# A two-layer relational graph network: eight 16-bit places per register load, eight PSUM banks in turn, and centring moved to ScalarE

## The chip, the cores and the metric

The kernel runs on one core of one Trainium2 chip. Its time is the device time of one execution in microseconds (us), from the median of several runs. The engines are named as the profile names them: PE is TensorE (PEld its weight loads, PEldq its sequencer), DVE is VectorE, ACT is ScalarE, POOL is GpSimd and SP is SyncE. PSUM has eight banks of 128 partitions by 512 fp32 words.

## The reference, cut to what matters

```python
def _rgcn_layer(x, src, dst, edge_type, w_rel, root, bias):
    xs = x[src]
    seg = dst * NUM_REL + edge_type                    # NUM_REL = 10
    sums = segment_sum(xs, seg); cnt = segment_sum(ones, seg)
    mean = (sums / maximum(cnt, 1)).reshape(N, NUM_REL, -1)
    return einsum('nrd,rdo->no', mean, w_rel) + x @ root + bias

h = maximum(_layernorm(x), 0.0)                        # N = 50000 rows of C = 128
edge_type = argmax(edge_attr_42[:, 16:-16], axis=1)    # E = 25000 edges, sorted by dst
h1 = relu(_rgcn_layer(h, src, dst, edge_type, w_rel1, root1, b1))
return x + _rgcn_layer(h1, src, dst, edge_type, w_rel2, root2, b2)
```

## The kernel before

Everything is fp32 in rows of C = 128. There are five stages, and each engine has one program written out in order, with semaphores between the engines.

**Sorting** (to about 134 us). Each edge gets its relation and a slot, so that 128 slots in a row (a tile) have one relation.

**Items of layer 1** (about 134 to 502 us). 49 items are groups of 1024 node rows, 26 are groups of 1024 gathered slots (an item is a flag and a number in `ITEMS1`, the flag true for slots). For item n, DVE takes the statistics (`stats`, `means`), subtracts the mean in place (`centre`) and later takes the reciprocal deviation (`scales`). PE turns the rows (`turn1`, L1161), ACT applies relu on the way out of PSUM (`turned`, L1051), PE multiplies with the root or the relation's weights (`product`, L1175), and ACT scales the result (`away`, L1066; eight instructions of 128x128 for each item). The slots' rows are gathered by POOL, one indirect DMA of 128 rows for each tile (L566), into a ring of four groups of eight tiles, `eg`. The slots' products go to DRAM (`slots1`), the nodes' stay in SBUF (`acc`, 30 groups) or wait in DRAM.

**Adds of layer 1** (506 to 1085 us). The slots' products are added to the nodes in order of dst. The edges in that order make NT = 196 tiles of 128, the nodes NB = 391 blocks of 128; a walk over both has 586 steps, and each step is one matmul of a one-hot matrix (DVE, L987) with a tile in `eg`, accumulated into a block of PSUM. POOL gathers the tiles again from `slots1` into the ring `eg`. Four steps are a quad (147), three quads a unit (49). Both the tile's place in `eg` and the block's place in PSUM depend on the data, so PE's sequencer works them out in registers: `tile_at` has one 32-bit word for each quad with four 5-bit tile places, and for each step the tile's address is cut out by shift and mask, and the block's place follows by subtracting it from the step's number. At the start of a unit PE loads two more registers, how many groups must be in `eg` and how many banks must be ready, and waits for both.

The sums stand in four PSUM banks, four blocks each: `G[m % 4]` for bank m of 98. ACT copies a bank's old values in (`cleared`, L1099), PE adds, ACT copies it out (`summed`, L1109). Bank i + 4 is copied in just behind bank i's copy out. The other four banks (`Td`, `Md`) belong to the items. SP stores each finished group of 1024 rows and brings back groups that wait in DRAM.

**Items of layer 2** (1085 to 1391 us) and **adds of layer 2** (1404 to 1995 us, the walk backwards) have the same form, without statistics.

Of the kernel before, what the change touches and what calls it, by code (L numbers as in the profile page):

```python
# [4 lines left out]
F32, I32, BF16 = mybir.dt.float32, mybir.dt.int32, mybir.dt.bfloat16  # L5
# [42 lines left out]
X_RING = 5  # L48
SORT_RING = 8
# [94 lines left out]
def build(nc, x, src, dst, attr, w_rel1, root1, b1, w_rel2, root2, b2, out):  # L144
    ctx = ExitStack()
    with ctx:
# [98 lines left out]
        tile_at = sb("tile_at", [1, QUADS], I32)  # L245
# [7 lines left out]
        sd, rs = sb("sd", [P, 4, K]), sb("rs", [P, 4, K])  # L253

        ps = [ctx.enter_context(nc.psum_tensor(f"bank{n}", [P, HC], F32)) for n in range(4)]
        Td, Md = ps[0:2], ps[2:4]
        sums = ctx.enter_context(nc.psum_tensor("sums", [P, 4 * HC], F32))
        G = [sums[:, q * HC:(q + 1) * HC] for q in range(4)]

        S = {}  # L260
        for name in ("attr_in attr_in2 ids_in rows_in edge_in consts_in made pads_set rank_in offs lanes "
# [3 lines left out]
                     "mean centred std par run_in bits dve_own pool_own act_own pe_ticks pool_ticks act_ticks").split():  # L265
# [381 lines left out]
        def _(dve):  # L647
# [121 lines left out]
            def centre(n):  # L769

                dve.wait_ge(S["mean"], n + 1)
                V.tensor_tensor(rows_of(n), rows_of(n), mv[:, n % 4, :, 0].unsqueeze(2).to_broadcast([P, K, C]),
                                ALU.subtract).then_inc(S["centred"], 1)
# [122 lines left out]
            def step_places():  # L896

                o = slice(0, 1)
                quads = lambda v: v[o].rearrange("p (q k) -> p q k", k=4)
# [5 lines left out]
                a, c = quads(row_a), quads(row_c)  # L905
                own.done(V.scalar_tensor_tensor(c[:, :, 0], c[:, :, 1], 32.0, c[:, :, 0], ALU.mult, ALU.add))
                own.done(V.scalar_tensor_tensor(c[:, :, 0], c[:, :, 2], 1024.0, c[:, :, 0], ALU.mult, ALU.add))
                own.done(V.scalar_tensor_tensor(tile_at[:, :], c[:, :, 3], 32768.0, c[:, :, 0], ALU.mult, ALU.add))
                V.tensor_scalar(tile_at[:, :], tile_at[:, :], 7, None, ALU.logical_shift_left)
# [121 lines left out]
        def _(act):  # L1031
# [52 lines left out]
            def cleared(layer, i):  # L1084
# [13 lines left out]
                wait(act, S["summed"][layer], i - 3)  # L1098
                A.activation(G[m % 4], four_blocks(m), ACT.Copy).then_inc(S["clear"][layer], 1)  # L1099

            def summed(layer, i, word):
# [7 lines left out]
                A.activation(four_blocks(m), G[m % 4], ACT.Copy).then_inc(S["summed"][layer], 1)  # L1109
                return word  # L1110

            def sums_of(layer):
                for i in range(4):
                    cleared(layer, i)
                word = None
                for i in range(BANKS):
                    word = summed(layer, i, word)
                    cleared(layer, i + 4)

            act.wait_ge(S["tables"], 1)  # L1120
            act.wait_ge(S["bits"], 1)
# [18 lines left out]
        def _(pe):  # L1140
# [38 lines left out]
            def turn1(n):  # L1179
                if n >= len(ITEMS1):  # L1180
                    return
                pe.wait_ge(S["centred"], n + 1)
# [80 lines left out]

            pe.wait_ge(S["tables"], 1)
            for q in range(4):
                ins = T.matmul(G[q], ident[:, :], w_all[:, 0:HC], start=True, stop=True)
            ins.then_inc(S["bits"], 1)


            def adds(layer, q):
# [17 lines left out]
                ins.then_inc(S["added"][layer], 1)  # L1290

            for q in range(QUADS):
                adds(0, q)

# [29 lines left out]

            for q in range(QUADS):
                adds(1, q)
# [24 lines left out]
```

## Time and profile before

| | |
|---|---|
| median of 3 runs | 2000.85 us (1997.25 to 2000.97) |
| the profiled execution | 2001.48 us, its span 1999.7 us |
| busy: PE, DVE, POOL, ACT | 1438.5, 918.7, 845.6, 656.4 us |
| granted TensorE clock, mean | 0.666 |
| largest group | L1288, the adds' matmuls, 844.0 us |

The profile is that of one execution, so sums are made against its 2001.48 us. A granted clock of 1.00 is 2.4 GHz, 0.50 is 1.2 GHz. An fp32 matmul shows as two records on PE, so a quad of four matmuls is "x8" in a row. PE's register instructions are listed with PEldq and are not counted as busy. An idle time put down to "issue" is one in which the engine waited for nothing that the profile shows.

### The profile page before, as it was taken

To read this page: it belongs to the slowest core of one execution; us is meant where nothing else is said; L and a number is where in the kernel's file an instruction comes from. 1 tells how busy PE (TensorE), PEld (TensorE's weight loads), DVE (VectorE), ACT (ScalarE), POOL (GpSimd) and SP (SyncE) were. 2 spreads that over 40 slices of the span, in tenths; PEclk is the share of its full clock that TensorE was granted. 3 is DMA by queue.
4 is the path that set the end of the run, shared out by engine and by line. 5 is a ranking of instruction groups with operands and counts; after the bars stand their busy time and mean duration, and the time that the engine had idled before them with its cause. 6 is when DMAs were issued, how large, how long until landed. Compare 5 with 4: busy or idle time off the path is not lost.

```text
span 1999.7 us, 32617 instructions
## 1 busy us (share of the span) xinstructions
PE 1438.5 (72%) x6382; PEld 1119.1 (56%) x6382; DVE 918.7 (46%) x3215; ACT 656.4 (33%) x1565; POOL 845.6 (42%) x810
## 2 busy tenths in 40 slices
PE   0786678778777777777776888776677766676676
PEld 0556568667454555455555887776445544444444
DVE  7989999678222222222222565444222222222222
ACT  0776469669222112211121333222121112111111
POOL 1228878773433243333301777770723333333310
PEclk9987789889555555555555999888555555555555
DMA  6014568553233332221113667895334332222211
GB/s 173 1 38 141 162 206 265 158 156 104 89 106 117 116 112 67 65 75 64 64 48 95 189 207 219 274 322 193 104 113 121 93 110 74 64 64 64 64 53 53
DMA packets 211335, 240.03 MB, mean 120 GB/s; under 512 B 19119, under 2 KB 173161, under 8 KB 210921
## 3 DMA queue, kind: packets, MB, share of 16 engines
q1 hardware_dynamic: 185832, 185.99, 29.2%
q0 software_dynamic: 25344, 51.96, 10.2%
q8 instruction: 95, 1.56, 0.3%
q14 instruction: 64, 0.52, 0.1%
HBM read 139.20 MB, written 98.68 MB: 119 GB/s over the span
## 4 chain that ended last, share of the span: by engine, by line
PE 50%; issue 16%; POOL 15%; DVE 8%; DMA 4%; ACT 4%; SPq 1%; ACTq 0%; DVEq 0%; POOLq 0%
PE sums L1288 42%; POOL eg L566 15%; PE sums L1153 3%; DMA xr<-pre 3%; PE bank L1175 3%; DVE one_hot L987 2%; ACT sums L1099 2%; ACT acc L1109 2%; DVE st L759 1%; PE bank L1161 1%; SPq L385 1%; DMA eg<-in_x,src_all 1%; DVE mv L766 1%; DVE eg L736 0%; ACT acc L1066 0%
## 5 line engine op out<-in xcount | busy, mean ns | idle before, releaser
L1288 PE MATMUL sums<-eg,one_hot 128*128 x2344 | 844.0, 498 | 342.2 <-issue 200.4
L1288 PEld LDWEIGHTS sums<-eg,one_hot 128*128 128x128 f32 x2344 | 587.2, 311 | 599.4 <-issue 586.2
L987 DVE TENSOR_SCALAR one_hot<-n_no,near,inv 128x128 f32<-128x128 f32 x1172 | 327.7, 349 | 848.8 <-PE sums L1288 848.8
L566 POOL DMA_INDIRECT eg<-slots,place x392 | 373.7, 953 | 745.0 <-PE sums L1288 560.6
L1175 PE MATMUL bank<-w_all,dT 128*128 128x128 f32 (+1 forms) x2400 | 369.8, 309 | 90.7 <-ACT acc L1066 35.0
L1109 ACT ACTIVATE acc<-sums 128x512 f32<-128x512 f32 x196 | 117.0, 597 | 938.6 <-PE sums L1288 938.6
L1175 PEld LDWEIGHTS bank<-w_all,dT 128*128 128x128 f32 x2400 | 336.2, 210 | 120.1 <-issue 106.9
L566 POOL DMA_INDIRECT eg<-in_x,src_all x200 | 251.2, 1256 | 132.2 <-DVE src_all L742 70.8
L566 POOL DMA_INDIRECT eg<-pre,src_pre x200 | 201.4, 1007 | 141.2 <-DMA pre<-acc 80.5
L1129 ACT ACTIVATE dT<-bank,b1c 128x512 f32<-128x512 f32 x150 | 96.1, 684 | 202.8 <-PE bank L1161 201.3
L1099 ACT ACTIVATE sums<-acc 128x512 f32<-128x512 f32 x196 | 117.4, 601 | 23.4 <-issue 2.3
L1066 ACT ACTIVATE outr<-bank,rs 128x128 f32<-128x128 f32 x360 | 100.6, 394 | 10.1 <-PE bank L1175 8.5
L1161 PE MATMUL bank<-w_all,xr 128*128 128x128 f32 x544 | 81.2, 299 | 27.4 <-DMA xr<-pre 20.6
L1038 ACT ACTIVATE eg<-acc 128x209 bf16<-128x209 f32 x196 | 71.7, 457 | 58.3 <-DVE acc L725 44.6
L1153 PE MATMUL sums<-eg 128*128 128x209 bf16 (+1 forms) x392 | 72.0, 324 | 24.7 <-DVE eg L737 21.0
L1051 ACT ACTIVATE dT<-bank 128x512 f32<-128x512 f32 x150 | 86.2, 659 | 3.4 <-PE bank L1161 3.2
L1161 PEld LDWEIGHTS bank<-w_all,xr 128*128 128x128 f32 x544 | 69.6, 155 | 30.3 <-DMA xr<-pre 22.3
L759 DVE BATCH_NORM_STATS2 st<-xr 128x6 f32<-128x128 f32 x392 | 80.2, 278 | 0.0
L1161 PE MATMUL bank<-w_all,eg 128*128 128x128 f32 x416 | 59.4, 290 | 23.3 <-DMA eg<-pre,src_pre 23.3
L1153 PEld LDWEIGHTS sums<-eg 128*128 128x128 bf16 (+1 forms) x392 | 49.1, 148 | 47.3 <-DVE eg L737 26.7
L1001 DVE TENSOR_TENSOR xr<-xr,w_all 128x1024 f32<-128x1024 f32 x49 | 59.7, 1218 | 17.7 <-DMA xr<-in_x 17.6
L1066 ACT ACTIVATE acc<-bank,rs 128x128 f32<-128x128 f32 x240 | 65.8, 408 | 1.7 <-PE bank L1175 1.6
(196 smaller groups left out, 687.9 us busy)
## 6 DMA issues: line engine op xcount, KB each, us to landing
xr<-in_x SPq DMA_DIRECT2D x96, 512.0 KB
slots<-outr SPq DMA_DIRECT2D x52, 512.0 KB, 3.2
pre<-acc SPq DMA_DIRECT2D x49, 512.0 KB, 2.8
out_rows<-acc SPq DMA_DIRECT2D x48, 512.0 KB, 3.3
pre<-outr SPq DMA_DIRECT2D x19, 512.0 KB, 3.7
acc<-pre SPq DMA_DIRECT2D x19, 512.0 KB, 4.2
xr<-pre SPq DMA_DIRECT2D x19, 512.0 KB, 7.8
spill<-outr SPq DMA_DIRECT2D x19, 512.0 KB
```

The source lines that it names most:

```text
L566: pool.indirect_dma_start(eg[:, e % 4, k, :], None, table, bass.IndirectOffsetOnAxis(ap=rows[:, K * e + k:K * e + k + 1], axis=0)).then_in ...
L759: ins = V.bn_stats(st[:, k, :], rows_of(n)[:, k, :])
L987: ins = V.tensor_scalar(one_hot[:, b, :], n_no[:, :], near[:, step:step + 1], inv[:, step:step + 1], ALU.is_equal, ALU.mult)
L1051: A.activation(dT[:, n % 2, h * HC:(h + 1) * HC], Td[h][:, :], ACT.Relu).then_inc(S["hT"][h], 1)
L1066: ins = A.activation(to[:, HT * h + k, :], Md[h][:, k * C:(k + 1) * C], ACT.Copy, scale=rs[:, n % 4, HT * h + k:HT * h + k + 1])
L1099: A.activation(G[m % 4], four_blocks(m), ACT.Copy).then_inc(S["clear"][layer], 1)
L1109: A.activation(four_blocks(m), G[m % 4], ACT.Copy).then_inc(S["summed"][layer], 1)
L1129: A.activation(dT[:, n % 2, h * HC:(h + 1) * HC], Td[h][:, :], ACT.Relu, bias=b1c[:, :]).then_inc(S["hT2"][h], 1)
L1153: ins = T.matmul(G[0][:, 0:TILES + 1], lanes, sort_tiles(j), start=j == 0 and v == 0, stop=j == J - 1 and v == len(planes) - 1)
L1161: ins = T.transpose(Td[h][:, k * P:(k + 1) * P], rows[:, HT * h + k, :], ident[:, :])
L1175: ins = T.matmul(Md[h][:, k * C:(k + 1) * C], dT[:, n % 2, (HT * h + k) * P:(HT * h + k + 1) * P], weights, start=True, stop=True)
L1288: ins = T.matmul(sums[:, bass.ds(to, C)], one_hot[:, b, :], eg_flat[:, bass.ds(at, C)], start=False, stop=False, skip_group_check=True)
```

## The change

Three things are changed.

1. **Places.** `step_at` holds two 16-bit integers for each step, the tile's place in `eg` and the block's place in PSUM, both ready as element offsets. One register load takes the eight integers of a quad into eight registers, without the run-time bounds check. For each matmul one fused register instruction makes both addresses.
2. **Banks.** All eight PSUM banks are one tensor `sums`, and both stages use it: the items bank 0 to 3 (and bank 4 to 7 for small things), the adds all eight in turn (`RING = 8`), so that bank i + 8 is copied in behind bank i's copy out. Therefore PE waits for all items to have left the banks before each adds stage, touches all eight banks with a 512-column matmul (eight of them, once for each layer; before four, once), and ACT's first copies in wait for that. Before the second items PE waits for all 98 banks to have been copied out.
3. **Centring.** For slots, DVE no longer subtracts the mean. It negates the means (`nm`, 8 numbers for each partition), and ACT does relu(x + nm) with eight instructions of 128x128. Nodes are centred by DVE as before.

```diff
-        tile_at = sb("tile_at", [1, QUADS], I32)
+        step_at = sb("step_at", [1, STEPS, 2], I16)
...
-        ps = [ctx.enter_context(nc.psum_tensor(f"bank{n}", [P, HC], F32)) for n in range(4)]
-        Td, Md = ps[0:2], ps[2:4]
-        sums = ctx.enter_context(nc.psum_tensor("sums", [P, 4 * HC], F32))
-        G = [sums[:, q * HC:(q + 1) * HC] for q in range(4)]
+        sums = ctx.enter_context(nc.psum_tensor("sums", [P, RING * HC], F32))
+        bank = [sums[:, q * HC:(q + 1) * HC] for q in range(RING)]
+        Td, Md, G = bank[0:2], bank[2:4], bank[4:8]
...
                 dve.wait_ge(S["mean"], n + 1)
+                if ITEMS1[n][0]:
+                    V.tensor_scalar(nm[:, n % 4, :], mv[:, n % 4, :, 0], -1.0, None, ALU.mult).then_inc(S["negated"], 1)
+                    return
...
+            def centre(n):
+                if n >= len(ITEMS1) or not ITEMS1[n][0]:
+                    return
+                act.wait_ge(S["negated"], n - nth_nodes(ITEMS1, n) + 1)
+                for k in range(K):
+                    ins = A.activation(rows_of(n)[:, k, :], rows_of(n)[:, k, :], ACT.Relu, bias=nm[:, n % 4, k:k + 1])
+                ins.then_inc(S["shifted"], 1)
...
                 turned(n)
                 deviations(n + 2)
+                centre(n + 2)
                 if n >= 1:
                     away(n - 1)
...
-                wait(act, S["summed"][layer], i - 3)
-                A.activation(G[m % 4], four_blocks(m), ACT.Copy).then_inc(S["clear"][layer], 1)
+                wait(act, S["summed"][layer], i - RING + 1)
+                A.activation(bank[m % RING], four_blocks(m), ACT.Copy).then_inc(S["clear"][layer], 1)
...
-            for q in range(4):
-                ins = T.matmul(G[q], ident[:, :], w_all[:, 0:HC], start=True, stop=True)
-            ins.then_inc(S["bits"], 1)
+            def added_to(turned, left, n):
+                for h in range(2):
+                    pe.wait_ge(S[turned][h], n)
+                    pe.wait_ge(S[left][h], n)
+                for q in range(RING):
+                    ins = T.matmul(bank[q], ident[:, :], w_all[:, 0:HC], start=True, stop=True)
+                ins.then_inc(S["bits"], 1)
...
-                word = pe.value_load(tile_at[0:1, sq:sq + 1], min_val=0, max_val=(1 << 27) - 1)
+                _, at = nc.values_load_multi_w_load_instructions(
+                    step_at[0:1, 4 * sq:4 * sq + 4, :].rearrange("p s v -> p (s v)"), engines=[mybir.EngineType.PE],
+                    min_val=0, max_val=(4 * RING - 1) * C, skip_runtime_bounds_check_because="places modulo 32")
                 pe.wait_ge(S["hot"][layer], q + 1)
                 for k, b, step in quad_steps(layer, q):
-                    at = (word >> (5 * (k if layer == 0 else 3 - k))) & (31 * C)
-                    to = ((step % 16 + 32) * C - at) & (15 * C)
-                    ins = T.matmul(sums[:, bass.ds(to, C)], one_hot[:, b, :], eg_flat[:, bass.ds(at, C)],
+                    v = 2 * (step % 4)
+                    ins = T.matmul(sums[:, bass.ds(at[v + 1], C)], one_hot[:, b, :], eg_flat[:, bass.ds(at[v], C)],
                                    start=False, stop=False, skip_group_check=True)
...
+            pe.wait_ge(S["summed"][0], BANKS)
```

PE, start of the adds of layer 1 and of their first quad, before (L1277, L1278 load the unit's two registers, L1283 the quad's word; ISA is a fused register instruction or a bounds check):

```order
L1268 MATMUL sums<-w_all 128x512 [waits tables]
L1268 MATMUL sums<-w_all 128x512 x3
L1277 TENSOR_LOAD need_up
L1277 ISA x2
L1278 TENSOR_LOAD clear_up
L1278 ISA x2
L1283 TENSOR_LOAD tile_at [waits ready0,clear0]
L1283 ISA x2
L1288 REGISTER_ALU [waits hot0]
L1288 ISA
L1288 REGISTER_ALU x2
L1288 ISA
```

The same place now (L1296, L1297 the unit's registers, L1302 the quad's eight, L1308 the matmuls):

```order
L1287 MATMUL sums<-w_all 128x512 [waits hT1,evac0,evac1,hT0,tables]
L1287 MATMUL sums<-w_all 128x512 x7
L1296 TENSOR_LOAD need_up
L1296 ISA x2
L1297 TENSOR_LOAD clear_up
L1297 ISA x2
L1302 TENSOR_LOAD step_at [waits ready0,clear0]
L1308 ISA [waits hot0]
L1308 MATMUL sums<-eg,one_hot 128x128
L1308 ISA
L1308 MATMUL sums<-eg,one_hot 128x128
```

The two instructions behind the quad's load are gone, and between two matmuls one instruction stands where there were six (with a register move that this list leaves out, seven).

ACT, one round of the items of layer 1, before (dT is the turned item, sd the deviation, L1066 the copy out):

```order
L1045 ACTIVATE sd<-mv,eps 128x8 [waits par,mean]
L1066 ACTIVATE outr<-bank,rs 128x128 [waits M0,par]
L1066 ACTIVATE outr<-bank,rs 128x128 x3
L1066 ACTIVATE outr<-bank,rs 128x128 [waits M1]
L1066 ACTIVATE outr<-bank,rs 128x128 x3
```

Now, where item n + 2 is one of slots (L1078 is the new centring):

```order
L1048 ACTIVATE sd<-mv,eps 128x8 [waits par,mean]
L1078 ACTIVATE eg<-eg,nm 128x128 [waits negated]
L1078 ACTIVATE eg<-eg,nm 128x128 x7
L1069 ACTIVATE outr<-sums,rs 128x128 [waits M0,par]
L1069 ACTIVATE outr<-sums,rs 128x128 x3
```

Eight instructions are put in between an item's deviation and the copy out of the item three places earlier.

## Rows read from the trace of the kernel before

**Rows 1.** Windows of the two adds: us, then each engine's busy us, PEclk, DMA share, GB/s

```profile
505.00:1085.00 580.00, 429.41 (x1175) 293.80 (x1176) 160.38 (x574) 114.86 (x193) 168.02 (x178) 0.50 0.25 82
1403.00:1999.00 596.00, 414.80 (x1172) 293.90 (x1172) 161.41 (x576) 115.05 (x192) 179.34 (x190) 0.50 0.29 82
```

**Rows 2.** Timeline of PE in the adds: start, us, group, idle before and its releaser

```profile
577.46 2.89 PE L1288 MATMUL sums<-eg,one_hot 128*128 x8 [2.06 <-ACT sums L1099]
580.83 2.90 PE L1288 MATMUL sums<-eg,one_hot 128*128 x8 [0.47 <-issue]
...
589.45 0.58 PE L1288 MATMUL sums<-eg,one_hot 128*128 x1 [2.19 <-ACT sums L1099]
```

**Rows 3.** Instructions of the adds on PE: ns min/median/max, first and last start

```profile
L1288 PEldq ALU_OP  x4394: 32/36/48, 505.6 to 1994.3; - x200
L1288 PEldq FUSED_REGOPS  x2344: 37/37/47, 505.7 to 1994.4; - x196
L1288 PE MATMUL sums<-eg,one_hot x2344: 275/423/578, 506.2 to 1994.9; 128*128 x196
L1288 PEldq MOVE  x1172: 29/29/33, 505.8 to 1994.1; - x196
...
L1283 PEldq TENSOR_LOAD <-tile_at x294: 294/302/912, 505.0 to 1990.8; - x147
...
L1277 PEldq FUSED_REGOPS  x98: 151/151/151, 499.1 to 1982.7; - x98
...
L121 PEldq EVENT_SEMAPHORE  x196: 51/51/51, 500.0 to 1983.9; - x196
```

**Rows 4.** PE in the items: turns, one slots' product, its register instructions, one window

```profile
141.58 1.97 PE L1161 MATMUL bank<-w_all,xr 128*128 128x128 f32 x8 [1.46 <-DVE xr L772]
...
139.60:143.00 3.40, 1.94 (x10) 1.54 (x9) 3.34 (x17) 1.27 (x3) 2.79 (x3) 0.50 0.64 178
...
459.60 1.04 PE L1161 MATMUL bank<-w_all,xr 128*128 128x128 f32 x8
461.41 2.80 PE L1175 MATMUL bank<-w_all,dT 128*128 x16 [0.77 <-issue]
...
L1175 PEldq ALU_OP  x728: 32/36/42, 167.6 to 1390.1; - x182
L1175 PEldq FUSED_REGOPS  x416: 46/55/70, 167.7 to 1390.2; - x139
```

**Rows 5.** Waits of PE for ACT's copies in, first adds, then second adds

```profile
PE sums L1288 <- ACT sums L1099: 99.5, 47, 3.1
...
PE sums L1288 <- ACT sums L1099: 24.2, 11, 2.3
```

**Rows 6.** POOL's gathers for the adds: timeline of their starts, and all of them

```profile
479.29 0.94 POOL L566 DMA_INDIRECT eg<-slots,place  x1 [32.39 <-DMA slots<-outr]
...
1395.02 0.94 POOL L566 DMA_INDIRECT eg<-slots,place  x1 [43.88 <-DMA slots<-outr]
1396.27 0.94 POOL L566 DMA_INDIRECT eg<-slots,place  x1 [0.31 <-issue]
...
L566 POOL DMA_INDIRECT eg<-slots,place x392: 938/944/1947, 479.3 to 1907.3; - x196
```

**Rows 7.** Start of each adds stage on PE

```profile
499.48 3.60 PE L1268 MATMUL sums<-w_all 128*128 128x512 f32 x8
...
1403.83 0.57 PE L1288 MATMUL sums<-eg,one_hot 128*128 x1 [13.02 <-issue]
```

**Rows 8.** Items of layer 1: ACT's copies out, its wait for the statistics, a subtraction and a gather

```profile
L1066 ACT ACTIVATE outr<-bank,rs 128x128 f32<-128x128 f32 x335 | 93.4, 393 | 9.4 <-PE bank L1175 8.0
...
ACT sd L1045 <- DVE mv L766: 76.9, 27, 12.3
...
214.97 1.23 DVE L772 TENSOR_TENSOR xr<-xr,mv 128x1024 f32<-128x1024 f32 x1
...
215.07 1.94 POOL L566 DMA_INDIRECT eg<-in_x,src_all  x1 [0.30 <-issue]
```

More of the change, by code:

```diff
@@ L3 @@
 from contextlib import ExitStack, nullcontext
-F32, I32, BF16 = mybir.dt.float32, mybir.dt.int32, mybir.dt.bfloat16
+F32, I32, I16, BF16 = mybir.dt.float32, mybir.dt.int32, mybir.dt.int16, mybir.dt.bfloat16
 ALU, ACT, AX = mybir.AluOpType, mybir.ActivationFunctionType, mybir.AxisListType
@@ L48 @@
 X_RING = 5
+RING = 8
 SORT_RING = 8
@@ L252, in build @@
         mv = sb("mv", [P, 4, K, 2])
-        sd, rs = sb("sd", [P, 4, K]), sb("rs", [P, 4, K])
-        ps = [ctx.enter_context(nc.psum_tensor(f"bank{n}", [P, HC], F32)) for n in range(4)]
-        Td, Md = ps[0:2], ps[2:4]
-        sums = ctx.enter_context(nc.psum_tensor("sums", [P, 4 * HC], F32))
-        G = [sums[:, q * HC:(q + 1) * HC] for q in range(4)]
+        sd, rs, nm = sb("sd", [P, 4, K]), sb("rs", [P, 4, K]), sb("nm", [P, 4, K])
+        sums = ctx.enter_context(nc.psum_tensor("sums", [P, RING * HC], F32))
+        bank = [sums[:, q * HC:(q + 1) * HC] for q in range(RING)]
+        Td, Md, G = bank[0:2], bank[2:4], bank[4:8]
         S = {}
@@ L264, in build @@
                      "ends_T count_mm tables rels_made last_in "
-                     "mean centred std par run_in bits dve_own pool_own act_own pe_ticks pool_ticks act_ticks").split():
+                     "mean centred shifted negated std par run_in bits dve_own pool_own act_own pe_ticks pool_ticks act_ticks").split():
             S[name] = sem(name)
@@ L898, in step_places @@
                 o = slice(0, 1)
-                quads = lambda v: v[o].rearrange("p (q k) -> p q k", k=4)
                 units = lambda v: v[o].rearrange("p (u n) -> p u n", n=12)
@@ L904, in step_places @@
                 own.done(V.tensor_copy(row_c[o], row_b[o]))
[L905 to L909, printed above, removed]
+                V.tensor_scalar(step_at[:, :, 0], row_c[o], float(C), None, ALU.mult)
+                own.done(V.tensor_copy(row_b[o], b_of[o]))
+                own.done(V.tensor_scalar(row_b[o], row_b[o], 4 * RING - 1, None, ALU.bitwise_and))
+                own.done(V.tensor_copy(row_c[o], row_b[o]))
+                V.tensor_scalar(step_at[:, :, 1], row_c[o], float(C), None, ALU.mult)
                 V.tensor_copy(need_up[:, :], units(row_a)[:, :, 11])
@@ L1108, in summed @@
                 alone(act, S["act_ticks"])
-                A.activation(four_blocks(m), G[m % 4], ACT.Copy).then_inc(S["summed"][layer], 1)
+                A.activation(four_blocks(m), bank[m % RING], ACT.Copy).then_inc(S["summed"][layer], 1)
                 return word
             def sums_of(layer):
-                for i in range(4):
+                act.wait_ge(S["bits"], layer + 1)
+                for i in range(RING):
                     cleared(layer, i)
@@ L1117, in sums_of @@
                     word = summed(layer, i, word)
-                    cleared(layer, i + 4)
+                    cleared(layer, i + RING)
             act.wait_ge(S["tables"], 1)
-            act.wait_ge(S["bits"], 1)
             sums_of(0)
@@ L1181, in turn1 @@
                     return
-                pe.wait_ge(S["centred"], n + 1)
+                d = nth_nodes(ITEMS1, n)
+                if ITEMS1[n][0]:
+                    pe.wait_ge(S["shifted"], n - d + 1)
+                else:
+                    pe.wait_ge(S["centred"], d + 1)
                 for h in range(2):
@@ L1262, in _ @@
             items1(SWITCH[6] + 1, len(ITEMS1))
-            pe.wait_ge(S["tables"], 1)
-            for q in range(4):
-                ins = T.matmul(G[q], ident[:, :], w_all[:, 0:HC], start=True, stop=True)
-            ins.then_inc(S["bits"], 1)
+            def added_to(turned, left, n):
[5 more added lines that the diff above has]
+                ins.then_inc(S["bits"], 1)
             def adds(layer, q):
@@ L1323, in _ @@
                 times2(n)
+            added_to("hT2", "evac2", len(ITEMS2))
             for q in range(QUADS):
```

2 lines of the change are left out of this document (added).

## The prediction, made before the changed kernel ran

> **What bounds the kernel now.** I read the windows by stage first, then PE's timeline inside a stage, then the sequencer's instructions, and last the queue of whoever would be late next. The two adds stages take 580 and 596 us of a span of 1999.7, so they are more than half of it [rows 1]. In neither is anybody but PE near its limit: of 580 us DVE is busy 160, ACT 115, POOL 168, and the DMA share is 0.25. PE is busy 429, but at a granted clock of 0.50, 1.2 GHz, all the way.
>
> Is PE's array the limit? A quad of four matmuls runs 2.90 us, 0.73 for each matmul, and the next quad starts 0.47 later on "issue" [rows 2]. In the items the array shows its own pace. A turn of four matmuls (8 records) takes 1.97 us at a granted clock of 0.50; less the last record's own 0.42 to 0.45 that is 0.22 for a record, 0.44 for a matmul. The same at the higher clock takes 1.04, by the same sum 0.22 for a matmul [rows 4]. So the array could do a matmul in 0.44 even at 1.2 GHz, and gets one every 0.73. Between them stand register instructions: 4394 ALU, 2344 fused and 1172 moves for 1172 matmuls, 6.75 for each [rows 3]. The slots' product in the items is a second point for their price: eight matmuls in 2.80 us, 0.35 each, with 728 ALU and 416 fused for 416 matmuls, 2.75 each [rows 4]. The difference, 0.375 us over 4.0 instructions, gives 0.094 us for a register instruction, though each is recorded at only 0.03 to 0.04, and leaves 0.09 for sending a matmul itself. PE is bound by its sequencer.
>
> A unit of three quads takes 11.99 us from start to start (577.46 to 589.45), and its last gap is 2.19, put down to ACT's copy in [rows 2]. These waits are 99.5 us in the first adds and 24.2 in the second [rows 5].
>
> **The change part by part.** *Places.* For each matmul 6.75 register instructions become one. By the prices above the sequencer then needs 0.09 + 0.09 = 0.18 us for a matmul, 0.74 for a quad. Before it stands the load of the quad. One register costs 0.302 [rows 3] and about 0.06 of hand-over. The trace has no load of eight values, and that is the open price here. From below it is 0.30, as if eight came as one; from above 8 x 0.302 = 2.42, as if each were a load. I take 0.30, since the one row that there is is a single TENSOR_LOAD instruction, and so is the new one; both ends stay for the range. A quad is then 0.36 + 0.74 = 1.10. A unit has, besides its three quads, two loads, two fused checks of 0.15 and two small instructions, and two events of 0.05 [rows 3]: 1.04 recorded plus eight hand-overs of 0.06, 1.5. A unit costs the sequencer 3.3 + 1.5 = 4.8 us, where it costs 11.8 now.
>
> The Trainium skill (Runtime: NRT & Kernel Launch, section on instruction fetch mechanics) speaks against this: TENSOR_LOAD costs about 200 ns a register even in bulk. No row here has more than one register; its single load agrees loosely, at 302. By that rule, which it gives for loads from HBM, eight registers would be an estimated 0.30 + 7 x 0.20 = 1.70 us, a unit 9.0 and the kernel about 1717.
>
> *What is late next.* POOL starts a gather every 1.25 us (1395.02, 1396.27) when it does not wait [rows 6]. A layer has 196, so 245 us, or 5.0 for each of 49 units. That is as much as the sequencer's 4.8. DVE's 160 and ACT's 115 us for a layer [rows 1] fit below. The array needs 12 x 0.22 = 2.6 at the higher clock and 12 x 0.44 = 5.3 at 1.2 GHz. The granted clock was 0.50 through both stages, with the array fed 0.44 in every 0.98 us. In the new version it would be fed nearly without a gap at 1.2 GHz, as in the items, where the clock rises. I expect 2.4 GHz for most of it.
>
> *First adds.* POOL starts at 479.29 [rows 6]; 479 + 245 = 724, and behind the last tiles' landing some twelve matmuls, about 732. PE starts at 506.2 [rows 3] now. Four touching matmuls take 3.60 [rows 7], eight take 7.2, so it starts at 510, and 510 + 49 x 4.8 = 745. The later one counts: the stage ends at 745 instead of 1085, minus 340.
>
> *Second adds.* POOL starts at 1395.0, gives 1640, and here the last group is a full one, 24 matmuls, two units: about 1653. PE starts at 1403.8 [rows 7], since the eight touching matmuls lie in the 13 us in which it waits for the first tiles; it alone would be done at 1639. So 1653 instead of 1995, minus 342.
>
> *Banks.* The waits of 99.5 and 24.2 us are inside these sums. With eight banks the copy in is four banks further ahead than PE needs, and ACT's two copies of 0.6 for each bank fit in 2.4 us of walk. That second items now wait for all 98 banks costs nothing: its gathers wait for the last store anyway.
>
> *Centring.* 26 items take a subtraction of 1.23 off DVE, 32 us, and put eight ACT instructions on. By L1066, 93.4 us for 335, 0.28 each [rows 8], that is 26 x 8 x 0.28 = 58 us more on ACT. ACT now waits 76.9 us for statistics in this stage [rows 8], and that idle time is the cover. DVE's relief also shortens gathers: one beside the subtraction took 1.94 where others take 0.94 [rows 6, 8]. If two in three of the 26 do so, POOL wins 17. From both sides: minus 20 (POOL's and DVE's relief come through, ACT has room) to plus 58 (no cover). I take 0, for the late part of the stage leaves ACT little room, while the early part leaves much.
>
> The Trainium skill (GPSIMD Engine Reference, 1. Specifications) says that POOL shares SBUF interfaces with VectorE and is disturbed by DVE instructions with two SBUF inputs. The subtraction is one, and the long gather beside it agrees. By it the denser one-hots, with one such input, would cost POOL nothing; in a 2-port mode they would. The median gather of 0.944 us in the adds shows no such cost.
>
> Sum: 2001.5 - 340 - 342 + 0 = 1320 us. The profiled run stands 0.6 above the median, so this is also the forecast for the median.
>
> **The rivals.** *Each value of a load costs.* For it: no row excludes it, and a load is a round trip that the sequencer sits out. Against it: the load is one instruction. Midway between the bounds, 1.36 us, a unit is 4.8 + 3 x 1.06 = 8.0 us, 391 a layer; the stages end at 901 and 1795: 1617 us. At 2.42 it is 11.2, 547 and 1929. With 0.75 it is 6.15, 301 and 1437. The page above belongs to this rival.
>
> *The clock stays at 1.2 GHz.* The array then sets 5.3 a unit, 260 a layer, ends at 770 and 1664: 1355 us. For it: 0.50 throughout both stages now. Against it: it was low with much less fed to the array.
>
> *ACT becomes the bound of the first items.* Without cover the 58 us come on top: 1378. For it: ACT also copies out of PSUM, and PE waits for that. Against it: 76.9 us of waiting.
>
> *It does not do what it says.* If matmuls with run-time addresses cost 0.73 for another reason than the register instructions, only ACT's waits go: 2001.5 - 124 = 1878. Against it: the product at 0.35.
>
> *Slower.* The place is the quad's load. If eight values come as eight loads with their hand-overs, 8 x 0.36 = 2.88 us, a unit is 12.5, 614 us a layer, and the stages end at 1124 and 2018. With ACT's 58 us uncovered that is 2001 + 39 + 23 + 58 = 2121. It decides from a load of about 2.46 us on, where 98 units of 11.3 have won just the 58 us and the later start. That is at the upper bound, so it needs both.
>
> **How the numbers follow.** Forecast 0.50, a price for each value 0.29, low clock 0.08, ACT 0.07, not as it says 0.02, slower 0.04. The likeliest time is 1320; its own range is 1285 (POOL's relief in the items, shorter units) to 1440 (a load of 0.75). For 8 in 10 I go up to 1720, a load of 1.7, which leaves out a third of the second case's 0.29, the last two, and a little below. A difference of 0.2%, 4 us, is what a measurement can tell. Faster by more has 0.95, within it 0.01, slower by more 0.04.
>
> **What would show it.** The load of the quad at 0.30 to 0.40 us: right; at 1.3 or more: the second case. In the adds quads at 1.1 to 1.6 us from start to start, a granted clock near 1.00, POOL busy three quarters of the stage with almost no wait for PE, no wait of PE for ACT's copy in, and each stage 235 to 260 us. In the items ACT at over 0.9 in the second half and the end still within 15 us of 502. If the stages take 250 and the clock is 0.50, the third case holds; if they take over 300, the load's or a register instruction's price was wrong.

## The result, and the profile after

| | before | after |
|---|---|---|
| median | 2000.85 us | 1826.0 us (1823.91 to 1826.61, 3 runs) |
| span of the profiled execution | 1999.7 | 1824.9 |
| granted TensorE clock, mean | 0.666 | 0.718 |

The ratio is 0.9129, 95% interval 0.9108 to 0.915. The kernel became faster by 175 us where 681 were forecast, and 1826 lies outside the range of 1285 to 1720.

The windows by stage of the changed kernel answer to [rows 1]; the one in the middle is the second items.

```profile
502.00:994.00 492.00, 287.24 (x1179) 248.18 (x1180) 160.64 (x574) 114.97 (x194) 164.45 (x174) 0.58 0.28 95
994.00:1311.00 317.00, 256.40 (x1811) 234.78 (x1809) 162.01 (x209) 97.71 (x154) 212.38 (x205) 0.92 0.74 231
1311.00:1822.00 511.00, 297.54 (x1172) 255.81 (x1172) 162.87 (x576) 114.92 (x193) 181.07 (x192) 0.52 0.33 94
```

The stages, from PE's first matmul of the adds to its last, take 488 us (504.0 to 992.4) and 506 us (1314.7 to 1820.4), where 235 to 260 each were forecast. PE is busy for less than 0.6 of them, DVE, ACT and POOL for at most 0.36, and the clock is still low. So no engine of the row is the bound, and PE's sequencer is the suspect again, which the windows do not count. Its instructions, the view of [rows 3] (ns min/median/max, first and last start):

```profile
L1302 PEldq TENSOR_LOAD <-step_at x294: 1914/1925/3422, 501.9 to 1815.2; - x147
...
L1308 PEldq FUSED_REGOPS  x1172: 55/55/65, 503.9 to 1818.7; - x196
L1308 PE MATMUL sums<-eg,one_hot x2344: 274/421/578, 504.0 to 1820.0; 128*128 x196
```

The register instructions went as forecast: one for a matmul, and the fused instructions of a quad stand 0.133 us apart in the trace, which is less than the 0.18 of the forecast. But the load of eight values takes 1.925 us, not 0.30. PE's timeline shows the two together (the view of [rows 2]), with the stores and loads of groups that SP issues in the same stretch:

```profile
1498.56 2.07 PE L1308 MATMUL sums<-eg,one_hot 128*128 x8 [2.07 <-DVE one_hot L990]
1501.09 2.04 PE L1308 MATMUL sums<-eg,one_hot 128*128 x8 [0.46 <-issue]
1504.95 1.15 PE L1308 MATMUL sums<-eg,one_hot 128*128 x8 [1.82 <-DVE one_hot L990]
1509.10 2.07 PE L1308 MATMUL sums<-eg,one_hot 128*128 x8 [2.99 <-issue]
```

```profile
1501.37 0.38 SPq L501 DMA_DIRECT2D out_rows<-acc  x1
1501.86 0.52 SPq L516 DMA_DIRECT2D acc<-spill  x1
```

```profile
L1302 PEldq TENSOR_LOAD <-step_at x1: 3275/3275/3275, 1501.5 to 1501.5; - x1
...
L1302 PEldq TENSOR_LOAD <-step_at x2: 1922/1924/1926, 1507.0 to 1509.7; - x2
```

The first of these last two rows is the load between the quads of 1501.09 and 1504.95, the second row holds the next two. Two quads are 2.53 apart when the load takes 1.92 (1.92, a hand-over of 0.06, and 4 x 0.133 make 2.51). Of the 147 loads of a stage 48 are more than a tenth longer in the first adds and 57 in the second, and this one, beside the transfers, is 3.28. The mean load is 2.18 us in the first adds and 2.29 in the second. A unit takes 10.04 and 10.36 us on average. Note what the view of idle time says of the third row: "1.82 <-DVE one_hot". The one-hots were the last semaphore to come in the trace, but the load ended at 1504.78, 0.17 before the matmul, so the load was the wait. The same holds in both stages: the one-hots are done later than the load by at most 13 us in all, though 117.4 us are put down to them below.

PE's waits, and the end of the first items (the view of [rows 5] and [rows 7]):

```profile
PE sums L1308 <- issue: 273.5, 223, 5.6
PE sums L1308 <- DVE one_hot L990: 117.4, 63, 2.2
```

```profile
492.88 7.11 PE L1287 MATMUL sums<-w_all 128*128 128x512 f32 x16 [1.38 <-ACT acc L1069]
504.01 1.22 PE L1308 MATMUL sums<-eg,one_hot 128*128 x4 [4.02 <-ACT sums L1111]
```

The eight touching matmuls take 7.1 us, as forecast (7.2). They start 6.6 us earlier than the four before [rows 7], although they now wait until all items have left the banks, which the four did not. The items themselves end 8.2 us earlier: ACT's last copy out ended at 500.9 before and ends at 492.7 now.

### The profile page after: what moved, and what is told of

It is laid out like the page before. It is cut to its first block, busy times and chain, and to the rows that moved or that the text cites. A ratio compares the mean times of both kernels' runs of the same rounds, so it can differ in the third digit from the quotient of the medians.

```text
span 1824.9 us, 25553 instructions
## 1 busy us (share of the span) xinstructions
PE 1188.8 (65%) x6406; PEld 1036.1 (57%) x6406; DVE 895.4 (49%) x3216; ACT 710.1 (39%) x1773; POOL 824.4 (45%) x810
## 4 chain that ended last, share of the span: by engine, by line
PE 35%; issue 16%; POOL 8%; DVE 5%; DMA 4%; ACT 4%; SPq 0%; ACTq 0%; DVEq 0%; POOLq 0%
PE sums L1308 32%; POOL eg L567 8%; DVE one_hot L990 5%; DMA xr<-pre 4%; PE sums L1187 2%; ACT sums L1111 2%; ACT acc L1121 2%; PE sums L1173 1%; PE sums L1287 0%; DVE outr L1020 0%; DMA eg<-pre,src_pre 0%; SPq L370 0%; DMA pre<-acc 0%; SPq L484 0%; DMA eg<-slots,place 0%
## 5 line engine op out<-in xcount | busy, mean ns | idle before, releaser
L1308 PE MATMUL sums<-eg,one_hot 128*128 x2344 | 584.0, 428 | 419.9 <-issue 273.5
L1308 PEld LDWEIGHTS sums<-eg,one_hot 128*128 128x128 f32 x2344 | 503.2, 317 | 501.8 <-issue 501.8
L1187 PE MATMUL sums<-w_all,dT 128*128 128x128 f32 (+1 forms) x2400 | 368.9, 308 | 89.9 <-ACT outr L1069 39.5
L1187 PEld LDWEIGHTS sums<-w_all,dT 128*128 128x128 f32 x2400 | 333.4, 207 | 122.0 <-issue 108.5
L1141 ACT ACTIVATE dT<-sums,b1c 128x512 f32<-128x512 f32 x150 | 95.8, 684 | 205.6 <-PE sums L1173 205.4
L1069 ACT ACTIVATE outr<-sums,rs 128x128 f32<-128x128 f32 x360 | 101.8, 444 | 5.5 <-PE sums L1187 5.0
L1173 PE MATMUL sums<-w_all,xr 128*128 128x128 f32 x544 | 79.7, 295 | 25.9 <-DMA xr<-pre 19.1
L1054 ACT ACTIVATE dT<-sums 128x512 f32<-128x512 f32 x150 | 91.6, 735 | 1.5 <-PE sums L1173 1.2
L1173 PEld LDWEIGHTS sums<-w_all,xr 128*128 128x128 f32 x544 | 68.6, 154 | 28.7 <-DMA xr<-pre 20.8
L1069 ACT ACTIVATE acc<-sums,rs 128x128 f32<-128x128 f32 x240 | 69.6, 539 | 2.2 <-PE sums L1187 2.1
```

What stands on the lines that cost most here:

```text
L1054: A.activation(dT[:, n % 2, h * HC:(h + 1) * HC], Td[h][:, :], ACT.Relu).then_inc(S["hT"][h], 1)
L1069: ins = A.activation(to[:, HT * h + k, :], Md[h][:, k * C:(k + 1) * C], ACT.Copy, scale=rs[:, n % 4, HT * h + k:HT * h + k + 1])
L1141: A.activation(dT[:, n % 2, h * HC:(h + 1) * HC], Td[h][:, :], ACT.Relu, bias=b1c[:, :]).then_inc(S["hT2"][h], 1)
L1173: ins = T.transpose(Td[h][:, k * P:(k + 1) * P], rows[:, HT * h + k, :], ident[:, :])
L1187: ins = T.matmul(Md[h][:, k * C:(k + 1) * C], dT[:, n % 2, (HT * h + k) * P:(HT * h + k + 1) * P], weights, start=True, stop=True)
L1308: ins = T.matmul(sums[:, bass.ds(at[v + 1], C)], one_hot[:, b, :], eg_flat[:, bass.ds(at[v], C)], start=False, stop=False, skip_group_chec ...
```

## The experiments

All runs but the last group change the changed kernel; ratios are against the kernel before. Unit and load averages and counts are taken from the traces, over all units or loads of a stage.

**Undoing the load.** `word_per_quad` brings back the word and its arithmetic, with eight banks and ACT's centring kept.

```diff
-                _, at = nc.values_load_multi_w_load_instructions(step_at[0:1, 4 * sq:4 * sq + 4, :]...)
+                word = pe.value_load(tile_at[0:1, sq:sq + 1], min_val=0, max_val=(1 << 27) - 1)
-                    ins = T.matmul(sums[:, bass.ds(at[v + 1], C)], one_hot[:, b, :], eg_flat[:, bass.ds(at[v], C)],
+                    at = (word >> (5 * (k if layer == 0 else 3 - k))) & (31 * C)
+                    to = ((step % 32 + 32) * C - at) & (31 * C)
+                    ins = T.matmul(sums[:, bass.ds(to, C)], one_hot[:, b, :], eg_flat[:, bass.ds(at, C)],
```

> The changed kernel with the places undone: one 32-bit word for a quad again, shifted, masked and subtracted on PE; eight banks and ACT's centring stay. Theory V (each value that a load brings costs its own time, 0.30 us for one and 0.23 for each further): load 0.30, but some six register instructions for each matmul again; quads 3.3 us apart, a unit 11.6, the kernel at 1960. Rival (the places gained little, the banks gained most): units at 10 to 10.4 as in the changed kernel, 1826 to 1880. If the load's long cases (2.7 and 3.1 us, one in three) come from something beside it, one load in three is long here too, but by less.

Measured: 1994.85 us, ratio 0.9975 (0.9959 to 0.999). The 1960 of theory V was missed by 35 us, and the rival's 1880 by more. The register work is therefore worth nearly all of the gain. The miss is in the units: 11.6 us were expected, and they take 11.88 and 12.11, since quads stand 3.42 apart and not 3.3. That is what the kernel before has with four banks (11.88 and 12.12). So eight banks shorten nothing here, and the waits of PE say the same:

```profile
PE sums L1307 <- ACT sums L1111: 125.2, 57, 5.0
```

With eight banks the waits put down to ACT's copies in are as large as with four (99.5 and 24.2 us [rows 5]). So they were no waits for a bank. The gap at a unit's start holds PE's own two loads, their checks and events, and then the quad's load; ACT's semaphore was merely the last one there. Two kernels from further below bear this out. Both have eight banks, and they differ only in how a unit's two counts are loaded and checked; the waits put down to ACT in the first adds are these, `eight_words` first and then `one_gate_load` with its shorter load:

```profile
PE sums L1316 <- ACT sums L1119: 54.1, 34, 2.7
```

```profile
PE sums L1321 <- ACT sums L1124: 27.7, 27, 2.7
```

The forecast took 124 us for these waits in its rival "it does not do what it says"; in this kernel there was nothing to gain.

**Fewer values in a load.** `four_words` has one 32-bit word for each step with both places; `two_words` has two for each quad, four tile places in one and four block places in the other. Both take the places out by division and remainder, in two fused instructions for a matmul.

```diff
+                    step_at[0:1, 4 * sq:4 * sq + 4], engines=[mybir.EngineType.PE], min_val=0, max_val=32 * 31,
...
+                    word = words[step % 4]
+                    at, to = word % 32 * C, word // 32 * C
```

```diff
+                    step_at[0:1, sq, :], engines=[mybir.EngineType.PE], min_val=0, max_val=(1 << 20) - 1,
...
+                    at, to = ((word // 32 ** j if j == 3 else word // 32 ** j % 32 if j else word % 32) * C for word in (tiles, blocks))
```

> The changed kernel with one 32-bit word for each step, tile place and bank place in it: the load brings four values in the same 16 bytes. PE takes them apart by division and remainder, two fused register instructions for a matmul in place of one. Theory V: the load takes 0.30 + 3 x 0.23 = 1.0 us, quads 2.0 apart, a unit 7.6, the kernel at about 1570. Rival B (a load costs by its bytes): the load stays at 1.92, quads 2.9 apart, the kernel at about 1845. A fused instruction with division may cost more than 0.094; at 0.30 it would be 1650 by V.

> The changed kernel with two 32-bit words for a quad, four tile places in one and four bank places in the other, taken apart by division and remainder in two fused register instructions for a matmul: two values, 8 bytes. Theory V: load 0.30 + 0.23 = 0.53 us, quads 1.5 apart, a unit 6.1, the kernel at about 1425; POOL's 5.0 us for a unit and the array's 5.3 at 1.2 GHz are close then. Rival B (by bytes): 0.30 + 4 x 0.135 = 0.84, a unit 7.0, about 1510.

Measured: 1513.41 us for four words (0.7562, 0.7541 to 0.7583), 1639.86 for two (0.8201, 0.8179 to 0.8223). Both theories missed both times (1570 and 1845 for four words, 1425 and 1510 for two); neither had foreseen that four values would be cheaper than two. The loads, four_words first and then two_words:

```profile
L1301 PEldq TENSOR_LOAD <-step_at x294: 327/335/1042, 506.1 to 1508.3; - x147
L1308 PEldq FUSED_REGOPS  x2344: 42/94/177, 506.5 to 1509.9; - x196
```

```profile
L1307 PEldq TENSOR_LOAD <-step_at x294: 529/544/1654, 506.6 to 1623.7; - x147
L1314 PEldq FUSED_REGOPS  x2344: 47/124/212, 507.2 to 1625.9; - x196
```

Four 32-bit values come in 0.335 us, hardly more than one (0.302); two take 0.544, as theory V had it. The rival, a price by bytes, is wrong too, since these 16 bytes cost a sixth of what eight 16-bit values in 16 bytes cost. A matmul with its two fused instructions takes 0.33 us from start to start in four_words and 0.39 in two_words, where the one with product and sum alone takes 0.133. That makes two_words slow (8.16 us a unit in the first adds, 6.1 expected). The clock rose to 0.833 and 0.779.

**The kind alone.** `eight_words` keeps all eight values of a quad and one fused instruction for a matmul, and changes the kind of the integers. The wide table lies in `dT`, which is free during the adds, and DVE fills it at the start of each.

```diff
+                V.tensor_copy(wide_at, step_at[0:1, :, :].rearrange("p s v -> p (s v)")).then_inc(S["widened"], 1)
...
-                    step_at[0:1, 4 * sq:4 * sq + 4, :].rearrange("p s v -> p (s v)"), engines=[mybir.EngineType.PE],
+                    wide_at[:, 8 * sq:8 * sq + 8], engines=[mybir.EngineType.PE],
```

> The changed kernel with its eight places of a quad as 32-bit integers: at the start of each adds stage DVE widens the table of 16-bit places into 32-bit ones (1,176 values on one partition, some 1.5 us, about 3 in all), and the quad's load brings eight of those. Everything else stays, one fused instruction for a matmul. Four 32-bit values took 0.335 us where two took 0.54 and eight 16-bit ones 1.92. Theory K (the kind and grouping decide: whole groups of four 32-bit values come at once): load 0.36 to 0.40, quads 1.0 apart for the sequencer, a unit 4.5; then POOL's gathers (5.0 a unit) or the way from a quad's end over DVE's one-hots to the quad after next are late, units 5.0 to 5.8 and the kernel at 1320 to 1410. Rival N (each register beyond four costs again): 0.335 + 4 x 0.23 = 1.26, quads 1.9, a unit 7.2, the kernel at 1540. Rival V (32-bit values cost as 16-bit ones do): 1826.

Measured: 1406.47 us, ratio 0.7011 (0.6988 to 0.7033), at the upper end of what theory K gave.

```profile
L1310 PEldq TENSOR_LOAD <-dT x294: 585/594/2035, 506.1 to 1404.1; - x147
```

```profile
506.00:788.00 282.00, 192.06 (x1172) 168.30 (x1172) 162.35 (x574) 113.86 (x193) 165.13 (x174) 0.89 0.50 166
1103.00:1406.00 303.00, 199.11 (x1172) 177.50 (x1172) 161.60 (x576) 112.08 (x189) 180.38 (x191) 0.84 0.55 157
```

This is the run that settles the cause. Eight values, the same number, the same single instruction, and 0.594 instead of 1.925: 420 us in the kernel for the kind of an integer. Theory K had the kind right and the price wrong: it gave this load 0.36 to 0.40, and units take 5.76 and 6.22 us where it gave 5.0 to 5.8. The wide table also lies elsewhere, but the place is hardly the reason: the table of `four_words` has as many bytes as that of 16-bit values and is declared at the same place, and its loads are of the cheap kind.

**The law of the load.** `load_shapes` set bare loads behind the last sums.

> The changed kernel with bare loads into PE's registers behind its last sums, four of each kind: 1 to 8 values of 32 bits, 1 to 8 of 16 bits, and four of 32 bits that start 4, 8 and 12 bytes further on. Theory K: 32-bit loads of 4 and 8 take 0.33 to 0.40, those of 2, 3, 5, 6 and 7 have 0.23 for each value outside a group of four; 16-bit ones cost 0.30 + 0.23 for each further value at any count. Rival (the row of 16 aligned bytes is what counts): four 32-bit values from a place off by 4, 8 or 12 bytes are dear, 0.9 to 1.0. The time of the kernel: 1826 and about 40 us more, for 76 loads.

It told nothing of loads: values that nothing used were left out of the program. It is a repeat of the changed kernel, at 1825.3 us. `load_shapes2` uses them:

```diff
+                _, got = nc.values_load_multi_w_load_instructions(v, engines=[mybir.EngineType.PE], min_val=0, max_val=top,
...
+                total = got[0]
+                for one in got[1:]:
+                    total = total + one
+                T.matmul(sums[:, 0:C], one_hot[:, 0, :], eg_flat[:, bass.ds(total & 1023, C)], start=True, stop=True)
```

> The changed kernel with loads into PE's registers behind its last sums, four of each kind, each followed by the sum of its values and one matmul at that address: 1 to 8 values of 32 bits, 1 to 8 of 16 bits, and four of 32 bits that start 4, 8 and 12 bytes further on. (In load_shapes the values were not used, and the loads were not in the program.) Known: one value 0.30, two of 32 bits 0.54, four 0.335, eight 0.59, eight of 16 bits 1.92. Theory K: four 32-bit values come at once for 0.26 to 0.33, values outside a group of four cost 0.23 each: three 0.77, five 0.57, six 0.80, seven 1.03; of 16-bit values each further one costs 0.23 at any count, four of them 1.0. Rival (16 aligned bytes are what counts): four 32-bit values from a place off by 4, 8 or 12 bytes are dearer, 0.6 to 1.0, where K has 0.335.

The loads of a window, four of each kind: 32-bit ones of 1, 2, 3, 4, 5 and 8 values, then 16-bit ones of 4 and 8, and last four 32-bit values that start 4 bytes further on.

```profile
L1355 PEldq TENSOR_LOAD <-clear_up x4: 303/320/944, 1812.1 to 1814.5; - x4
...
L1355 PEldq TENSOR_LOAD <-clear_up x4: 531/532/543, 1815.1 to 1817.8; - x4
...
L1355 PEldq TENSOR_LOAD <-clear_up x4: 764/766/768, 1818.7 to 1822.1; - x4
...
L1355 PEldq TENSOR_LOAD <-clear_up x4: 329/336/339, 1823.3 to 1825.5; - x4
...
L1355 PEldq TENSOR_LOAD <-clear_up x4: 584/588/605, 1826.3 to 1829.4; - x4
...
L1355 PEldq TENSOR_LOAD <-clear_up x4: 588/594/599, 1841.6 to 1844.9; - x4
...
L1355 PEldq TENSOR_LOAD <-step_at x4: 982/984/986, 1856.3 to 1860.5; - x4
...
L1355 PEldq TENSOR_LOAD <-step_at x4: 1915/1916/1917, 1884.8 to 1892.0; - x4
...
L1355 PEldq TENSOR_LOAD <-clear_up x4: 996/1002/1013, 1894.4 to 1898.6; - x4
```

Theory K holds for which counts are cheap: a value by itself adds 0.23, and a group of four 32-bit values costs 0.34 for the first and 0.26 for the second. The rival holds for places: four of them that start 4, 8 or 12 bytes further on take 1.00, as four single values would. Of 16-bit values none comes in a group, at any count from one to eight.

**The long loads.** `small_transfers` lets SP issue the same transfers in the second adds, with an eighth of the bytes. It leaves most of the output unwritten.

```diff
-                sp.dma_start(out[base:base + full * P, :].rearrange("(k p) c -> p k c", p=P), place_of(g)[:, 0:full, :])...
+                sp.dma_start(out[base:base + P, :], place_of(g)[:, 0, :])...
-                sp.dma_start(flat(place_of(g)), held_rows(spill, g))...
+                sp.dma_start(flat(place_of(g))[:, 0:C], held_rows(spill, g)[:, 0:C])...
```

> The changed kernel, but in the second adds the store of each group of sums to the output and the load of the group that takes its place move one tile of eight, 64 KB in place of 512 KB (most of the output is not written, and those sums start from other data); issues, copies and waits stay. Theory T (the long load, one in three, is long because these transfers run beside it): in the second adds all loads of a quad take 1.92 us, units 9.3 apart in place of 10.36, the kernel at about 1775, while the first adds keep theirs of 2.7. Rival (ACT's copies or SP's issuing beside it make it long): 3.1 us for one in three as before, 1826.

Measured, in one run: 1766.51 us, 1775 expected. The loads of the second adds there:

```profile
L1301 PEldq TENSOR_LOAD <-step_at x147: 1915/1925/2174, 1302.8 to 1757.8; - x147
```

The longest is 2.17 us where the changed kernel has 3.42, and the mean 1.95 where it has 2.29. The first adds kept theirs (mean 2.18, longest 2.99). So it is the bulk of the transfers beside a load that makes it long, not SP's issuing nor ACT's copies, which stayed. The changed kernel's own trace agrees, for the first adds too: all 105 long loads have more than 50 GB/s of the hardware DMA queue's transfers beside them, and of the 189 others 19 do. In which part of the way they meet, no run shows.

**Banks and centring, each undone.**

```diff
-RING = 8                                                       # four_banks
+RING = 4
...
-                if ITEMS1[n][0]:                               # dve_centres
-                    V.tensor_scalar(nm[:, n % 4, :], mv[:, n % 4, :, 0], -1.0, None, ALU.mult)...
-                    return
...
-                centre(n + 2)
```

> The changed kernel with its ring of four banks again (the same four banks in turn, ACT's copies in run at most four ahead); places and centring as changed. With the word for a quad the eight banks stood at 1995 against 2001 of before, so they gained 6 us at most. If PE really waits for ACT's copies with four banks, as the waits put down to them say (99.5 + 24.2 us), units get longer by up to 2 us in the first adds: 1826 + 50 to 100. If that was only the last semaphore of several, ACT being done long before, the time is 1826 to 1832, within 0.3%. The four touching matmuls less save 3 us at most.

> The changed kernel with the gathered slots' rows centred by DVE again and no ACT instruction for them; places and banks as changed. The first items ended 7 us earlier in the changed kernel (492.9 for 499.5). If that is the centring's doing they end at 499 to 500 here and the kernel takes 1833. If it came from elsewhere (the waits at the stage's end), 1826. In no case is it faster, unless ACT's 58 us of work, which is not covered in the stage's second half, cost something that another part gave back: then 1810 to 1820.

Measured: four banks 1820.63 us (0.9082, 0.9059 to 0.9105), DVE's centring 1832.65 (0.9152, 0.9134 to 0.917). `load_shapes`, the changed kernel again and timed together with these two, has 1825.3. Eight banks gained nothing in this kernel; the median is 5 us better without them, which is at the edge of what the ratios can tell (0.9105 and 0.9108 are the ends that face each other). PE's first load of a quad came 2.1 us earlier with four, as four touching matmuls less make it. Centring on ACT gained about 7 us. With it undone the touching matmuls start at 502.58, 9.7 us later:

```profile
502.58 7.11 PE L1279 MATMUL sums<-w_all 128*128 128x512 f32 x16 [1.38 <-ACT acc L1066]
```

The windows of 350 to 450 us show the trade, first with ACT's centring, then with DVE's:

```profile
350.00:450.00 100.00, 78.63 (x561) 72.07 (x562) 71.00 (x414) 97.45 (x332) 55.91 (x53) 0.95 0.52 158
```

```profile
350.00:450.00 100.00, 71.70 (x504) 66.27 (x502) 69.84 (x360) 69.14 (x225) 78.89 (x66) 0.90 0.52 155
```

ACT is full (97.45 of 100) and PE nevertheless does more. POOL's gathers of this stage, again with ACT's centring first:

```profile
L567 POOL DMA_INDIRECT eg<-in_x,src_all x200: 940/944/4132, 134.6 to 419.8; - x100
```

```profile
L567 POOL DMA_INDIRECT eg<-in_x,src_all x200: 941/947/4131, 134.0 to 447.8; - x100
```

With DVE's centring 61 of the 200 gathers take more than 1.3 us, with ACT's 33, and together they take 27 us less, where the forecast had POOL win 17. The last one starts 28 us earlier, the stage ends only 9.7 us earlier. That ACT, being full, gives the rest back fits the windows; no run here tests it.

**A version that beats both.** `one_gate_load` is eight_words with the two counts of a unit in one aligned group of four (each twice), without their checks.

```diff
-                    groups = pe.value_load(need[0:1, u:u + 1], min_val=1, max_val=AG)
-                    fours = pe.value_load(clear[0:1, u:u + 1], min_val=1, max_val=BANKS)
-                    pe.wait_ge(S["ready"][layer], groups)
+                    _, (groups, fours, _, _) = nc.values_load_multi_w_load_instructions(gates[:, u, :], ...)
+                    pe.wait_ge(S["ready"][layer], groups & 127)
```

> eight_words, with the two counts that a unit waits for fetched by one load of four 32-bit values (two of them again) and masked by an AND each, in place of two loads with their checks. The two loads with checks take 1.3 us of a unit (0.30 + 0.15 + 0.02 and hand-overs, twice), the one with two ANDs 0.59. Units were 5.76 and 6.22 us there (147 loads of a quad at 0.75 and 0.71 on average, four fused instructions and matmuls at 0.53). If PE's sequencer is still the bound, a unit gets 0.7 shorter: 98 x 0.7 = 69 us, 1338. If POOL's gathers bound it (4 x 1.25 = 5.0 at least, 1.43 measured in the first adds), between 0 and 60 us of that: 1345 to 1400.

Measured: 1349.11 us, ratio 0.6747 (0.6729 to 0.6765). The second bound of the forecast, POOL's gathers, is now level with PE. The first row block is POOL's gathers of the first adds and what they waited for, the second the two stages:

```profile
L570 POOL DMA_INDIRECT eg<-slots,place x173: 940/944/1057, 504.5 to 728.0; - x173
...
  issue: 51.2, 163
  PE sums L1321: 7.3, 7
```

```profile
503.00:760.00 257.00, 179.13 (x1172) 154.67 (x1172) 160.96 (x574) 113.81 (x194) 166.26 (x174) 0.94 0.56 183
1076.00:1343.00 267.00, 184.63 (x1172) 160.80 (x1172) 161.96 (x576) 110.52 (x188) 181.40 (x190) 0.91 0.63 178
```

From 504.5 to 728.0 POOL waited for PE only 7.3 us; the rest is gathers 1.25 apart (0.94 and 0.31), as in [rows 6], 5.0 for a unit. PE's units take 5.24 and 5.47 us, and PE ends some 30 us behind POOL's last gather. The other candidate, the way over DVE's one-hots, to which 59.2 us of PE's waits are put down, is not it: they are done later than the load by at most 10 us in all. So PE's sequencer is still the later by a little, and down to POOL's 5.0 a unit there is an estimated 98 x 0.35 = 34 us left to take away.

> one_gate_load with a ring of four banks. In the changed kernel four banks cost nothing (1821 against 1826), since ACT had copied long before. Here a bank is full every 2.5 us, and ACT's two copies (1.2 us) and the way over the semaphores come between a bank's last matmul and its next first. Theory: still nothing, 0 to minus 6 us, for four banks are two units of room. Rival: now the ring is tight when a unit falls into few banks, and four banks cost 20 to 60 us.

`one_gate_four_banks` (the same with `RING = 4`) took 1361.91 us, 0.6821 (0.6804 to 0.6838): 13 us more, so neither the theory (nothing) nor the rival (20 to 60) was met. Here eight banks are worth something. It shows in the first adds alone, where a unit takes 5.53 us against 5.24 and POOL waits 17.7 us for PE against 7.3; in the second adds a unit has 5.48 against 5.47. Through which wait it comes no run shows: the waits put down to ACT are not longer.

## Why the prediction was wrong

**The bound** of the old kernel was right: PE's sequencer, by its register instructions. word_per_quad, with only the places undone, has all but 6 us of the old time.

**Register instructions** were right in number, and forecast a little too dear: a matmul takes 0.133 us, not 0.18.

**The step that failed is the load of the quad**, "I take 0.30, since the one row that there is is a single TENSOR_LOAD instruction". It measured 1.925 where nothing is beside it, 2.18 and 2.29 on average, which is also beyond the 1.7 at which the range ends. The argument was that one instruction costs like one instruction, and it had no row with a second value. Put into the forecast's own formula, 4.8 + 3 x (2.18 - 0.30) is 10.4 us for a unit, measured 10.04; 4.8 + 3 x (2.29 - 0.30) is 10.8, measured 10.36. So the rest of the sum is 0.4 too large for a unit, and the load is the whole error. The stages took 488 and 506 us where the forecast's 745 - 510 and 1653 - 1403.8 are 235 and 249. These 253 and 257 us too many, less the 6 by which the first adds began earlier than forecast, make all but 2 of the 506 us by which 1826 exceeds 1320.

The rival "each value of a load costs" was right for this load; no row could decide between it and the forecast. The Trainium skill's rule behind it (Runtime: NRT & Kernel Launch, section on instruction fetch mechanics), some 200 ns a register and given for loads from HBM, agrees with what was measured for this load: 0.23 for each further value, estimated 1.70 against 1.92. Its 1717 us were 109 too few, since the transfers beside the load and the 0.03 more for each value were missing. But the rule fails where four aligned 32-bit values come for 0.335. There the measurement decides. The forecast's argument, one instruction for one price, is nearly true of those four, and false even of eight 32-bit values, which take 0.594, twice the forecast's 0.30.

**The clock** was forecast near 1.00 and was 0.58 and 0.52, for PE was fed 8 records in 2.5 us and waited longer at each unit. It rose with the feeding, 0.74 and 0.72 with four words, 0.89 and 0.84 with eight, 0.94 and 0.91 at the end. It was a consequence, not the bound: from the third quad of a unit to the first of the next, 2.24 us pass besides the load, whether the third quad took 1.15 us (17 units) or 2.07 (79 units).

**POOL as the next bound** at 5.0 us a unit fits what the last runs show, though the changed kernel never came near it. one_gate_load did, with units of 5.24 and 5.47, stages of 257 and 267 us where 235 to 260 were forecast, and 1349 us where 1320 were.

**Banks**: the sum had no term for them, which held for this kernel. But the rival "it does not do what it says" took the 99.5 and 24.2 us put down to ACT as time that the banks would remove, and that was wrong, as word_per_quad showed.

**Centring**: 0 was forecast between minus 20 and plus 58, and about minus 7 measured. Both halves of the argument are in the trace, the relief of the gathers (27 us, 17 forecast) and ACT at its limit. That they nearly cancel is luck as much as judgement, for the forecast took 0 between two bounds and did not work it out.

**What is open**: where a load and a transfer meet, why 16-bit values never come in a group, and through which wait eight banks gain their 13 us in the fastest kernel.

## What to carry to other kernels

One instruction is not one price: before a table is packed narrower, ask in which form the engine's register load takes it, and measure a load of the very kind and count. Here four 32-bit values on a 16-byte border were nearly free, and 16-bit ones cost three times as much for the same eight places.

An idle time named after an engine is only the last semaphore. Where the waiting engine's own sequencer has loads in that gap, add them up first; if they fill the gap, the named engine is innocent.

## What the runs showed of the hardware that was not expected

- A load of registers from SBUF on PE (`load_shapes2`; the groups of four also in `four_words` and `eight_words`): 0.30 us for one value and 0.23 for each further one; for 32-bit values on a place that is a multiple of 16 bytes from the table's start, 0.336 for four, 0.588 for five and 0.594 for eight; 1.00 for four that start 4, 8 or 12 bytes off; 16-bit values 0.98 for four and 1.92 for eight.
- Such a load gets longer beside 512 KB transfers between SBUF and HBM: 1.92 becomes up to 3.4 us, and with transfers of 64 KB it stays below 2.2 (`small_transfers`). In the kernel before, 37 loads of one value in the second adds take 0.65 us on average and up to 0.91, not 0.30, and all of them have such transfers beside them.
- A matmul whose addresses take one fused register instruction with product and sum follows the last one by 0.133 us; with two fused instructions that hold a division or a remainder it is 0.33 us (`four_words`). The recorded times do not say which kind is dear: in `two_words` the same remainder is recorded at 0.14 us as the first of the two and at 0.05 as the second.
